# Attention output transposed by DMA, Wo's product at the step's end, first loads by input channels

### What is the reference?

```python
# x: [16, 2048, 1024]; H = 4 heads, K = V = 256, M = 64 slots
q = silu(x @ Wq); k = silu(x @ Wk); v = x @ Wv
f = log_sigmoid(x @ Wf) / 8; s = 1 - exp(f)
# per token t: hk = hk*exp(f) + k (x) s;  p = softmax(q/16 . hk)
#              hv = hv*exp(f) + s (x) v;  o = p . hv
o = o * rsqrt(mean(o*o, -1) + 1e-5) * g_norm_w        # per head
x = layernorm(x + o @ Wo)                             # x1
hidden = x @ W1 + b1                                  # 1024 -> 4096
w = cos(th) * w_real + sin(th) * w_imag
act = relu(hidden + w * w_imag * sin(th + 0.1*hidden) * 0.1)
y = layernorm(x + act @ W2 + b2)
```

### What was edited?

It has four parts. The normalised output is transposed by a DMA from SBUF to SBUF (`out_transpose` on the sync queue) in place of TensorE and VectorE's copy, and keys are so transposed from step 2 on instead of step 4. Wo's product of step u-1 moves from the middle to the end of step u, and its residual and norm to step u+1. ScalarE applies x1's norm (scale and bias) in place of GpSimd. The first loads come by input channels in pieces of 512 KB (in fp32), and the first products sum over input channels in the outer loop, over 8 PSUM banks. The order of fills, VectorE's, ScalarE's and GpSimd's work inside a step moves with it.

```diff
 # sync queue
+            def out_transpose(u):
+                e.wait_ge(S["dv_on"], 4 * u + 4)
+                if u >= 1:
+                    e.wait_ge(S["pe_A"], u)
+                e.dma_start(out=ofm[:], in_=otm[:].rearrange("p r h f -> p (r h f)"), transpose=True
+                            ).then_inc(S["d_oT"], 16)
...
             for u in range(NU):
-                if KD <= u + 2 < NU and has_update(u + 2):
-                    key_transpose(u + 2)
+                if u >= 1:
+                    out_transpose(u - 1)
                 (load of xres)
+                if 2 <= u < NU - 2 and has_update(u + 2):
+                    key_transpose(u + 2)
                 if u + 1 < NU and has_update(u + 1):
                     decay(u + 1)
...
+                if u >= 2:
+                    store_x1(u - 2)
 # gpsimd: loads
-            load_x(0)
-            for i in range(8):
-                e.dma_start(out=wk[:, i], in_=wk_h.ap()[:, i]).then_inc(S["d_wk%d" % i], 16)
-            load_x(1)
+            for i in range(4):
+                e.dma_start(out=xc[0][:, 2 * i:2 * i + 2], in_=xt_h.ap()[0, :, 2 * i:2 * i + 2]
+                            ).then_inc(S["d_xa%d" % i], 16)
+                for dc in (2 * i, 2 * i + 1):
+                    e.dma_start(out=wk[:, dc], in_=wk_h.ap()[:, dc]).then_inc(S["d_wk%d" % dc], 16)
...
 # gpsimd: norm of x1
-                e.tensor_scalar(x1f[:], x1p[:], sml[:, 41:42], sml[:, 45:46], ALU.subtract, ALU.mult
-                                ).then_inc(S["po_x1f"], 1)
+                e.tensor_scalar(sml[:, 46:47], sml[:, 41:42], sml[:, 45:46], -1.0, ALU.mult, ALU.mult
+                                ).then_inc(S["po_nm"], 1)
 # tensor
-            for it in START:
-                product(it)
+            for dc in range(8):
+                if dc % 2 == 0:
+                    e.wait_ge(S["d_xa%d" % (dc // 2)], 16)
+                e.wait_ge(S["d_wk%d" % dc], 16)
+                for f in range(8):
+                    k = mm(ps[f][:], wk[:, dc, f * 128:(f + 1) * 128], xc[0][:, dc, :], start=dc == 0, stop=dc == 7)
+                    if dc == 7:
+                        k.then_inc(S["pe_fill"], 1)
+            for i in range(8, 16):
+                product(qk_item(0, i))
...
                 k.then_inc(S["pe_L"], 1)
+                product(m[0])
+                product(m[1])
 (update of the state: keys, values)
-                product(m[0])
-                product(m[1])
-                if u >= 1:
-                    out_transpose(u - 1)
-                if f[1] is not None:
-                    product(f[1])
+                product(f[1])
+                if u + 1 < NU:
+                    gates(u + 1)
 (transposes of p)
-                if u >= 1:
-                    out_product(u - 1)
-                if u + 1 < NU:
-                    gates(u + 1)
+                product(f[2])
 (product W)
-                product(f[2])
+                if f[3] is not None:
+                    product(f[3])
 (output product)
-                if f[3] is not None:
-                    product(f[3])
                 if m[2] is not None:
                     product(m[2])
+                if u >= 1:
+                    out_product(u - 1)
 # vector
-                if u >= 4:
+                if u >= 1:
                     normalise_out(u - 1)
+                if u >= 2:
+                    residual(u - 2, 0)
+                    residual(u - 2, 1)
...
-                if u >= 1:
-                    evict_oT(u - 1)
...
-                if u >= 1:
-                    residual(u - 1)
 # scalar
+            def x1_apply(u):
+                s.wait_ge(S["po_nm"], u + 1)
+                s.wait_ge(S["d_sxf"], 16 * u)
+                s.wait_ge(S["d_sxb"], 16 * u)
+                act(x1f[:], x1p[:], AF.Identity, scale=sml[:, 45:46], bias=sml[:, 46:47]).then_inc(S["ac_x1f"], 1)
```

More of the change, by code:

```diff
@@ L161, in mids @@
         return [("w1", 0, 16), ("w1", 0, 17), None]
-    START = [qk_item(0, i) for i in range(8)] + [qk_item(1, i) for i in range(8)] + \
-            [qk_item(0, i) for i in range(8, 16)]
-    plan += START + [("z", 0), ("v", 0, 0), ("v", 0, 1)]
+    plan += [qk_item(0, i) for i in range(16)] + [("z", 0)] + [qk_item(1, i) for i in range(8)] + [("v", 0, 0)]
     for u in range(NU):
         f, m = fills(u), mids(u)
-        plan += [it for it in (f[0], m[0], m[1], f[1], f[2], f[3], m[2]) if it is not None]
+        v01 = ("v", 0, 1) if u == 0 else None
+        plan += [it for it in (f[0], v01, m[0], m[1], f[1], f[2], f[3], m[2]) if it is not None]
     for c in range(NC):
@@ L172, in build_program @@
     first3, first4 = idx[("w1", 0, 18)], idx[("w1", 1, 0)]
-    bank = [n % 2 for n in range(first3)]
+    bank = [0, 1, 2, 3, 4, 5, 6, 7, 0, 1, 2, 3, 4, 5, 6, 7, 4, 0, 1, 2, 3, 5, 7]
+    bank += [(n + 1) % 2 for n in range(len(bank), first3)]
     bank += [(bank[-1] ^ 1, bank[-1], 3)[i % 3] for i in range(first4 - first3)]
     bank += [i % 4 for i in range(len(plan) - first4)]
+    bank[idx[("w1", 0, 17)]], bank[idx[("w1", 0, 13)]] = 4, 5
+    for f, b in ((12, 0), (16, 1), (14, 0), (15, 1)):
+        bank[idx[("w1", 0, f)]] = b
     prev = [max([m for m in range(n) if bank[m] == bank[n]], default=None) for n in range(len(plan))]
@@ L253, in key_transpose, with store_x1 @@
                     e.wait_ge(S["ac_fill"], idx[("k", u // 4, 7)] + 1)
-                e.wait_ge(S["pe_D"], updates_before(u - 3))
+                if u >= 4:
+                    e.wait_ge(S["pe_D"], updates_before(u - 3))
                 e.dma_start(out=ktm[u % 4][:], in_=kf[u // 4 % 2][:, u % 4].rearrange("p f t -> p (f t)"),
                             transpose=True).then_inc(S["d_kT%d" % (u % 4)], 16)
+            def out_transpose(u):
[4 more added lines that the diff above has]
+                            ).then_inc(S["d_oT"], 16)
+            def store_x1(u):
+                e.wait_ge(S["ac_x1f"], u + 1)
+                e.dma_start(out=x1f_h.ap()[u * 128:(u + 1) * 128, :], in_=x1f[:]).then_inc(S["d_sxf"], 16)
             decay(0)
             for u in range(NU):
-                if KD <= u + 2 < NU and has_update(u + 2):
-                    key_transpose(u + 2)
+                if u >= 1:
+                    out_transpose(u - 1)
                 if u >= 2:
@@ L265, in _ @@
                             ).then_inc(S["d_xres%d" % (u % 2)], 16)
+                if 2 <= u < NU - 2 and has_update(u + 2):
+                    key_transpose(u + 2)
                 if u + 1 < NU and has_update(u + 1):
                     decay(u + 1)
-                if u >= 1:
[L269 to L277, removed]
+                if u < 2:
+                    key_transpose(u + 2)
+                if u == NU - 1:
+                    e.wait_ge(S["d_w2c"], 16 * 16)
+                    e.wait_ge(S["pe_fill"], idx[("v", NU - 1, 1)] + 1)
+                    e.wait_ge(S["d_oT"], 16 * (NU - 1))
+                    e.dma_start(out=w2[0][:], in_=w2b_h.ap()[:, 0:8, :]).then_inc(S["d_w2_0"], 16)
+                if u >= 2:
+                    store_x1(u - 2)
+                if 5 <= u < 9:
+                    i = u - 5
+                    e.wait_ge(S["d_sxb"], 16 * (i + 1))
+                    e.dma_start(out=x1t[:, :, i * 128:(i + 1) * 128], in_=x1b_h.ap()[i * 128:(i + 1) * 128, :],
+                                transpose=True).then_inc(S["d_x1t"], 16)
+            out_transpose(NU - 1)
+            store_x1(NU - 2)
             e.wait_ge(S["pe_L"], NU)
@@ L285, in _ @@
             e.dma_start(out=b2r[:], in_=b2_h.ap().broadcast_to([128, D])).then_inc(S["d_b2"], 16)
-            e.wait_ge(S["po_x1f"], NU)
-            e.dma_start(out=x1f_h.ap()[(NU - 1) * 128:NU * 128, :], in_=x1f[:]).then_inc(S["d_sxf"], 16)
+            store_x1(NU - 1)
             e.wait_ge(S["d_sxf"], 16 * NU)
@@ L319, in _, with load_x @@
         def _(e):
-            def load_x(c):
-                e.dma_start(out=xc[c % 2][:], in_=xt_h.ap()[c]).then_inc(S["d_x%d" % (c % 2)], 16)
-            load_x(0)
+            def load_x(c, first, last, n):
+                step = (last - first) // n
+                for dc in range(first, last, step):
+                    e.dma_start(out=xc[c % 2][:, dc:dc + step], in_=xt_h.ap()[c, :, dc:dc + step]
+                                ).then_inc(S["d_x%d" % (c % 2)], 16)
+            for i in range(4):
[3 more added lines that the diff above has]
+                    e.dma_start(out=wk[:, dc], in_=wk_h.ap()[:, dc]).then_inc(S["d_wk%d" % dc], 16)
             for i in range(8):
-                e.dma_start(out=wk[:, i], in_=wk_h.ap()[:, i]).then_inc(S["d_wk%d" % i], 16)
-            load_x(1)
+                e.dma_start(out=wq[:, i], in_=wq_h.ap()[:, i]).then_inc(S["d_wq%d" % i], 16)
+            e.dma_start(out=wf[:], in_=wf_h.ap()).then_inc(S["d_wf"], 16)
             for i in range(4):
-                e.dma_start(out=wq[:, 2 * i:2 * i + 2], in_=wq_h.ap()[:, 2 * i:2 * i + 2]).then_inc(S["d_wq%d" % i], 16)
```

(182 more changed lines are left out.)

62 lines of the change are left out of this document (19 added, 43 removed), and 4 rows, old and new, of the table sems.

### What does the profiler show before the change?

How to read it: one execution, slowest core, us unless ns; L and a number is a source line. 1 busy time by engine, 2 the same in 40 slices (tenths; PEclk the granted TensorE clock), 3 DMA queues, 4 the chain that set the end, 5 groups by cost and what they waited for, 6 DMA issues and landing times.

```text
span 1526.0 us, 25321 instructions; the slowest of 8 cores (1517.5 to 1526.0 us)
## 1 busy us (share of the span) xinstructions
PE 1482.5 (97%) x8240; PEld 713.5 (47%) x8240; DVE 691.4 (45%) x1357; ACT 565.0 (37%) x1095; POOL 519.2 (34%) x817
## 2 busy tenths in 40 slices
PE   5999998999999999999999999999999999999997
PEld 2454554555555554444444444444444444444443
DVE  0155443444454446662562552543642642733632
ACT  1565555555655555630230330320320421411310
POOL 2056665665666666642202202103102102003012
PEclk9999999999999999999999999999999999999998
DMA  9936769655757578797003013022021031031001
GB/s 151 150 78 122 127 123 124 153 112 129 131 120 140 113 128 144 159 234 231 27 6 120 15 36 103 0 68 71 1 70 69 1 84 55 1 97 70 15 28 56
DMA packets 105549, 139.63 MB, mean 92 GB/s; under 512 B 72878, under 2 KB 77004, under 8 KB 103500
## 3 DMA queue, kind: packets, MB, share of 16 engines
q1 hardware_dynamic: 92748, 95.54, 24.7%
q0 software_dynamic: 12672, 42.47, 17.1%
HBM read 114.89 MB, written 50.36 MB: 108 GB/s over the span
## 4 chain that ended last, share of the span: by engine, by line
PE 88%; DVE 3%; DMA 3%; issue 2%; POOL 1%; SPq 1%; ACT 1%; DVEq 0%; POOLq 0%; ACTq 0%
PE ps L497 28%; PE ps L678 26%; PE ps L472 12%; PE ps L517 7%; PE ps L488 5%; PE ps L662 2%; DMA xc<-xt 2%; PE ps L480 1%; PE ps L455 1%; DVE otm L735 1%; PE ps L624 1%; PE ps L670 1%; SPq L273 1%; PE ps L502 1%; PE ps L540 1%
## 5 line engine op out<-in xcount | busy, mean ns | idle before, releaser
L497 PE MATMUL ps<-x1t,w 128*128 128x512 bf16 x2048 | 446.1, 379 | 1.5 <-DVE uu L720 1.4
L497 PEld LDWEIGHTS ps<-x1t,w 128*128 128x128 bf16 x2048 | 199.5, 98 | 240.9 <-issue 2.8
L917 ACT ACTIVATE sn<-ps,fwork 128x512 bf16<-128x512 f32 x256 | 175.8, 687 | 250.8 <-PE ps L497 236.7
L720 DVE SCALAR_TENSOR_TENSOR uu<-sn,fwork,ps 128x512 bf16<-128x512 bf16 x256 | 190.9, 746 | 121.3 <-ACT sn L917 121.3
L435 POOL TENSOR_TENSOR small<-small 128x1 f32<-128x1 f32 x31 | 6.0, 193 | 645.1 <-DVE yp L841 645.1
L678 PE MATMUL ps<-w,acl 128*128 128x512 bf16 x928 | 205.0, 379 | 0.0
L678 PE MATMUL ps<-w,ach 128*128 128x512 bf16 x928 | 205.0, 379 | 0.0
L1021 ACT ACTIVATE junky<-yp 128x1024 bf16<-128x1024 f32 x31 | 32.8, 1057 | 406.3 <-DVE yp L841 393.4
L841 DVE SCALAR_TENSOR_TENSOR yp<-ps,xr 128x512 f32<-128x512 f32 x64 | 41.7, 689 | 257.1 <-PE ps L678 229.1
L678 PEld LDWEIGHTS ps<-w,ach 128*128 128x128 bf16 x928 | 90.9, 98 | 109.4
L678 PEld LDWEIGHTS ps<-w,acl 128*128 128x128 bf16 x928 | 90.8, 98 | 109.5
(11 more groups left out here) (130 smaller groups left out, 1578.1 us busy)
## 6 DMA issues: line engine op xcount, KB each, us to landing
xres<-x SPq DMA_DIRECT2D x32, 512.0 KB, 8.8
x1f_scr<-x1f SPq DMA_DIRECT2D x32, 512.0 KB, 3.8
xr<-x1f_scr SPq DMA_DIRECT2D x32, 512.0 KB, 3.4
y<-yp SPq DMA_DIRECT2D x31, 512.0 KB, 3.3
xc<-xt POOLq DMA_DIRECT2D x8, 1024.0 KB, 9.7
x1b_scr<-x1f POOLq DMA_DIRECT2D x32, 256.0 KB, 6.7
w2b_scr<-w POOLq DMA_DIRECT2D x16, 512.0 KB, 9.2
w<-w POOLq DMA_DIRECT2D x16, 512.0 KB, 13.0
```

What stands on the lines that cost most here:

```text
L497: k = mm(out[:], w1[f // 8][:, f % 8, dc, :], x1t[:, dc, :], start=dc == 0, stop=dc == 7)
L720: v.scalar_tensor_tensor(uu[m % 2][:], sn[m % 2][:], CC[:, f:f + 1], ps[bank[n]][:], ALU.mult, ALU.add).then_inc(S["dv_u"], 1)
L917: act(sn[m % 2][:], src[:], AF.Sin, scale=0.1, bias=BS[:, f:f + 1]).then_inc(S["ac_fill"], 1)
```

### How fast was the old version?

| | |
|---|---|
| time, median of 3 runs | 1531.36 us (1528.2 to 1817.48) |
| the profiled execution: its time, its span | 1527.64 us, 1526.0 us |
| span of the 8 cores | 1517.5 to 1526.0 us |
| busy: PE, PEld, DVE, ACT, POOL | 1482.5, 713.5, 691.4, 565.0, 519.2 us |
| granted TensorE clock, mean of the core | 0.996 |
| chain that ended last | PE 88%, DVE 3%, DMA 3%, issue 2% |
| moved in the first slice (38 us) | 151 GB/s, counted in bf16 where a load casts |

### What did the forecast say?

The prediction took TensorE to bound the kernel. It summed 21 us (transposes and their waits) + 9 (start) - 4 (new costs) = 26 us off, giving 1505 us, range 1494 to 1522.

### Faster or slower?

Slower: a run takes 3.4% more time than it did.

The change made the kernel slower: 1.0344 times the kernel before, 95% interval 1.0289 to 1.0399. The predicted time was 1505 us; the four executions with no die at a lower clock took 1577.5 to 1589.9 us, the profiled one 1579.72 us with a span of 1578.2 us on core 3.

The account below looks back on a forecast made before the run.

Parts of the forecast that it names:

- Transposes off TensorE: 14 to 19 us, their waits 3 to 4: TensorE's stream: removing eight output transposes in each of 32 steps saves 14 to 19 us, their waits 3 to 4 us.
- 1 us for the keys: TensorE's stream: removing 16 of the 32 key transposes, half of 2.4 us, counted as 1 us saved.
- the price of the new DMA: Between normalised output and Wo's product: slow DMA transpose landings, beside key transposes and loads, cost 2 to 4 us in all.
- The slack of 2 us: In a median step the transposed output lands at 12 to 12.5 us, Wo's product is due at about 14.4 us.
- The order of a step: Inside a step: VectorE's residuals ahead of the softmax chain may cost 1 to 2 us more.
- 8 to 10 us gained at the start: Before step 0: loading by input channels brings the point near 66 us to 56 to 58 us, 8 to 10 us gained.
- in by about 20 us: Start: 3 MB at the first slice's 151 GB/s arrive by about 20 us plus queue start; first eight products end near 24 us.
- TensorE bounds the kernel: Whole kernel: TensorE is 97% busy at full granted clock and 88% of the chain of waits.
- x1's norm costs nothing on ScalarE: x1's norm, moved from GpSimd to ScalarE, is off the path.
- The strongest way to slower: Both transposes of a step land after 16 to 17 us; TensorE waits 2 us in 30 steps, about 1565 us; slower 0.08.

### Why was the prediction wrong?

**Main cause, missed: the second half of each next chunk's x is issued too late.** The step that failed is a term put at nothing without a reason: the prediction gave the later loads of x no cost, and took the products between the steps' short ones as fed. The change also splits the load of x for the chunks from 2 on into halves, which the list of its four parts leaves out, and puts the second half behind GpSimd's gate arithmetic, one step later: issued at 131.2 us, wanted at 132.9 us, there at 141.2 us. TensorE waited 29.6 us in six steps on the slowest core (20.3 to 29.6 us over the eight), and matmuls at half clock behind the waits cost it about 8 us more. With all four pieces issued together at the end of the step before, the changed kernel took 1549.0 us, 1.0104 times the kernel before, instead of 1.0344. With the late half put alone into the kernel before, that took 1.0221 times its time. Both directions show it, and it is about 37 of the 52 us (28 to 46 us by the intervals; with the late half alone six cores at full clock took 27 to 35 us more). Of the rest, 10 us are the order of a step, below, and 6 us were left when both were mended.

The issue time could have been read beforehand: in the kernel before the load took 8.4 to 12.7 us from issue to landing and was issued 14.1 to 17.5 us ahead of its use. Moving half of it by about 13 us left no room.

The Trainium skill says why such a load stands in GpSimd's stream: in "DMA: Bandwidth & Descriptors", section "SWDGE vs HWDGE vs iDMA", a DMA that casts can be issued from GpSimd only. The trace agrees as far as it goes: all the loads of x that turn fp32 into bf16 are GpSimd's, between its arithmetic.

**"Transposes off TensorE: 14 to 19 us, their waits 3 to 4".** The mechanism held for a plain step, the sum did not (its terms, with 1 us for the keys, add up to 18 to 24 us, where 19 to 23 was written). With the other two faults removed, a plain step took 18.01 us with the DMA transpose and 18.45 us with TensorE's, 0.44 us for eight transposes. But the whole kernels took 1538.5 and 1535.4 us: nothing gained. The failed term is the price of the new DMA, said to be 2 to 4 us. The slack of 2 us that was read from one plain step was mostly there in the plain steps, where landings of 11.0 to 11.6 us met no wait. It was not there in step 3, where the normalised output is ready 2.5 us later: that step took 21.8 us in the mean of the cores, 17.3 us with TensorE's transposes. Nor was it in the last attention step, and from there to the end the kernel with the DMA took 3.2 us more. In all, TensorE waited for the output in 2 to 5 steps per core, 2.7 to 8.5 us, with the clock behind the waits in addition. On three cores step 17 was 1.3 to 3.8 us longer than on the others, behind a small load of decay rows that landed after 8.3 to 10.9 us instead of 3.7 us; with TensorE's transposes none was late there. That the output's transposes on the same queue delayed that load is likely from this, but was not tested by itself.

**The order of a step, said to cost 1 to 2 us in all.** It cost more. VectorE's residual of an older step now stands ahead of the softmax chain, and TensorE no longer transposes at that place, so the second value product waited 0.70 us in most steps for a PSUM bank that ScalarE emptied only behind its exponential: 18.2 us in 22 steps of the changed kernel. Emptying it ahead of the exponential removed the wait and brought the time from 1.0104 to 1.0038 times the kernel before, 10 us. In the last four attention steps and just behind them VectorE's feed-forward work gave waits of 10.5 us (3.8 us before), which no run took away.

**"8 to 10 us gained at the start".** Nothing was gained: step 0 began at 67.5 us with one 1.7 us product fewer done, against 66.2 us (means over the eight cores: 64.7 and 66.6 us, so that nearly all of the lead is the missing product). The first matmul came earlier, at 12.9 instead of 15.8 us, but the eight first products ended at about 32.5 us, where they had ended at 31.6 us: summing over input channels in the outer loop, they need all 3 MB of x and Wk. The step that failed is "in by about 20 us": 151 GB/s was the mean of 38 us, but in the first 10 us of the changed kernel only 67 GB/s moved (117 GB/s before), in the next 10 us 147 GB/s, and the last of those 3 MB landed at 30.3 us. In the kernel before the same 3 MB were in at 26.8 us, which could have been read beforehand and is already well over 20 us. The waits for later pieces (2.66 and 1.48 us), for Wf (1.33 us) and for x's second chunk (0.99 us), and behind the last of them 24 matmuls in 6.99 us at a granted clock of 0.73 to 0.85, made up for the earlier start. This is read from the two traces; no run took the start apart, and why the first 10 us moved less is open.

**What held.** TensorE bounds the kernel. That x1's norm costs nothing on ScalarE was not tested by itself. The strongest way to slower that was named, waits for the transposed output in every step, was not the one that came: in the changed kernel that wait occurred once, 3.18 us. With x issued together, the gate product taken out early and TensorE's own transposes, the kernel is at 1.0021 times the time before (1.0003 to 1.0039); what is then left of the change gains nothing and costs at most 0.4%.

### What carries over to other kernels?

When a load is split or moved in an engine's program, write down for each piece when it is issued, how long such a piece takes to land, and when its first reader comes; here 37 us hung on leads of 1.7 to 4.5 us where 7 to 11 us were needed. When instructions leave a full engine, look at what they were hiding: the wait behind them surfaces at the same place. And do not value a DMA in a loop by one plain step and its median landing time: look for the steps in which its input is ready later or nothing stands behind it. Here step 3 and the end cost 7.7 us in the mean, where the other steps gained 7.5 us.

### What did the runs show of the hardware?

A wait of 8.33 us of TensorE cost about 1.7 us more than itself: eight matmuls behind it took 3.57 instead of 1.89 us at a granted clock of 0.50. Already a wait of 2.14 us, in a step with several smaller ones, was followed by a clock of 0.68 for 4 us. The Trainium skill, "TensorE: Matmul & The Clock Gate", Part 1, section "What's actually happening", says that "the default state is throttled, and activity releases the throttle"; the trace agrees, with 0.50 late in the wait and behind it, and 0.99 once the work went on.

The issue of a DMA transpose can hold the sync queue for long, and everything behind it in that queue starts later. In the changed kernel the output's, the first of a step, took 1.2 to 2.6 us and the keys' behind it 2.7 to 5.7 us from step 3 on; with x issued together and the gate product taken out early the keys' took over 7 us five times, up to 7.75 us. In the kernel before, 23 of the 26 took 1.4 to 1.8 us. The output's transpose ahead of it is not needed for the long ones: without it, but still behind the residual's load of x, the keys' took 1.2 to 6.5 us. What makes them long was not tested.

With the late half of x in the kernel before, cores 6 and 7 kept a granted clock of 0.81 for 160 us in which TensorE hardly waited, while cores 0 to 5 had 0.96 to 0.99 there. What set it off was not tested.
